# Moving the unread matmuls of self-attention: out of units two to eight, into the projections of heads

**Trace summary.** How to read it: one execution, slowest core, us unless ns; L and a number is a source line. 1 busy time by engine, 2 the same in 40 slices (tenths; PEclk the granted TensorE clock), 3 DMA queues, 4 the chain that set the end, 5 groups by cost and what they waited for, 6 DMA issues and landing times. The chain is left out here.

```text
span 1603.4 us, 28222 instructions
## 1 busy us (share of the span) xinstructions
PE 1404.6 (88%) x11139; PEld 844.6 (53%) x11141; DVE 960.6 (60%) x2415; ACT 717.7 (45%) x1484; POOL 156.9 (10%) x216
## 2 busy tenths in 40 slices
PE   5799898899889878997889887998869899997998
PEld 4444454556444544445444454445425577775676
DVE  4567465654677646756467555766554477776333
ACT  2456423232466435654266444664333466664221
POOL 1212100200012100222012110222000000000000
PEclk9989999999989998999989999899989899999999
DMA  3100001010000000000000000000010200000000
GB/s 113 65 10 2 1 1 68 30 42 1 1 21 2 1 19 21 2 1 19 1 21 2 1 18 2 21 2 0 19 54 1 107 1 1 1 1 1 1 1 14
DMA packets 5593, 27.74 MB, mean 17 GB/s; under 512 B 672, under 2 KB 3040, under 8 KB 4704
## 3 DMA queue, kind: packets, MB, share of 16 engines
q1 hardware_dynamic: 5472, 25.98, 4.4%
HBM read 25.46 MB, written 0.52 MB: 16 GB/s over the span
## 5 line engine op out<-in xcount | busy, mean ns | idle before, releaser
L652 DVE TENSOR_REDUCE minus_max<-ps 128x2 f32<-128x1024 f32 (+2 forms) x320 | 255.7, 822 | 92.7 <-PE ps L642 86.1
L980 ACT ACTIVATE scratch<-ps 128x512 f32<-128x512 f32 (+1 forms) x480 | 228.9, 531 | 159.4 <-PE ps L888 158.7
L163 PE MATMUL ps<-pick 128*128 128x512 f16 x556 | 174.9, 405 | 40.0 <-issue 14.9
L962 POOL TENSOR_SCALAR_AFFINE_SELECT scratch<-scratch 128x512 f32<-128x512 f32 x160 | 100.0, 637 | 678.4 <-ACT scratch L980 678.3
L1135 PEld LDWEIGHTS ps<-weights,hidden 128*128 128x128 f32 x1216 | 143.6, 192 | 26.7 <-issue 23.5
L888 PE MATMUL ps<-stacks 32*128 32x512 f16 (+3 forms) x640 | 146.9, 320 | 3.9 <-DVE stacks L1010 3.9
L902 PE MATMUL ps<-scratch,stacks 128*32 128x256 f32 (+2 forms) x1600 | 126.3, 397 | 22.9 <-DVE hidden L996 22.9
L1135 PE MATMUL ps<-weights,hidden 128*128 128x128 f32 x1216 | 144.2, 275 | 2.2 <-DVE hidden L1188 2.2
L1188 DVE TENSOR_TENSOR hidden<-hidden,ps 128x512 f32<-128x512 f32 x88 | 60.4, 688 | 99.0 <-ACT hidden L1168 98.5
L163 PEld LDWEIGHTS ps<-pick 128*128 128x128 f16 x556 | 51.0, 101 | 122.8 <-issue 63.0
L1168 ACT ACTIVATE hidden<-ps 128x512 f32<-128x512 f32 x88 | 52.6, 598 | 139.2 <-PE ps L1114 139.2
(11 more groups left out here) (284 smaller groups left out, 2320.2 us busy)
## 6 DMA issues: line engine op xcount, KB each, us to landing
weights<-in_l3f SPq DMA_DIRECT2D x1, 4184.0 KB, 12.5
weights<-in_l2a SPq DMA_DIRECT2D x5, 707.5 KB, 4.7
weights<-in_l1f SPq DMA_DIRECT2D x1, 3076.0 KB, 10.2
weights<-in_l2b SPq DMA_DIRECT2D x4, 768.5 KB, 4.3
weights<-in_l0f SPq DMA_DIRECT2D x1, 2756.0 KB, 9.7
weights<-in_l3x SPq DMA_DIRECT2D x1, 2126.0 KB, 8.1
weights<-in_l0x SPq DMA_DIRECT2D x1, 2114.0 KB, 10.7
weights<-in_l2f SPq DMA_DIRECT2D x1, 1616.5 KB, 6.7
```

The lines of the kernel that those rows point to most:

```text
L163: core.nc.tensor.matmul(core.ps[:, SPIN_BANK, :] if bank is None else bank, left, right, start=True, stop=True)
L652: return core.nc.vector.tensor_reduce(core.minus_max[:, u % 2, i, first:first + HROWS + 1:HROWS], banks[:, :, 0:(i + 1) * P], AX.X, ALU.ma ...
L962: nc.gpsimd.affine_select(diagonal, diagonal, pattern=[[0, HPC], [1, P]], compare_op=ALU.is_ge, fill=0.0, base=0, channel_multiplier=-1).t ...
L980: nc.scalar.activation(core.head_probs[:, (u % 2) * HPC + k % HPC, at:at + w], ring_bank(place_of_tile(n))[:, 0:w], ACT.Exp, scale=float(H ...
```

**Timings so far.**

| | before |
|---|---|
| time, median of 3 runs | 1605.22 us (1603.49 to 1607.79) |
| profiled execution: its time / its span | 1605.26 us / 1603.4 us |
| PE (TensorE matmul) busy | 1404.6 us, 88% |
| DVE (VectorE) busy | 960.6 us, 60% |
| ACT (ScalarE) busy | 717.7 us, 45% |
| POOL (GpSimd) busy | 156.9 us, 10% |
| mean granted TensorE clock | 0.957 |
| unread matmuls (L163) | 556, 405 ns mean |

**Task.**

```python
        def sdpa(q, k, v, bias):
            scale = q.shape[-1] ** (-0.5)
            s = jnp.einsum('bhqd,bhkd->bhqk', q, k) * scale + bias
            p = jax.nn.softmax(s, axis=-1)
            return jnp.einsum('bhqk,bhkd->bhqd', p, v)
...
            for l in range(N_LAYERS):
                h = rmsnorm(x, n1[l])
                qkv = h @ Wqkv[l].T + bqkv[l]
                q, k, v = jnp.split(qkv, 3, axis=-1)
                q = apply_rope(split_heads(q, H), cos, sin)
                k = apply_rope(split_heads(k, H), cos, sin)
                v = split_heads(v, H)
                o = merge_heads(sdpa(q, k, v, causal_bias)) @ Wo[l].T + bo[l]
                x = x + o
```

**Modification.** In `scores` the unread matmul ahead of every third tile stays in unit 0 only. `self_attention` gets two at its start. In `project_heads`, each group of row scores from the third on gets two, written to the group's own first and second bank behind the wait for these banks. The four at the end of `self_attention` and those elsewhere stay.

```diff
@@ project_heads, TensorE
                             else:
                                 pe.wait_ge(max_ready, g - 1)
+                            if g >= 2:
+                                for k in range(2):
+                                    spin(core, 1, row_banks(g)[:, k, :])
                             row_scores(core, 0, g, row_banks(g)).then_inc(rows_ready, 1)
@@ self_attention, scores(u, k)
                 emptied(place_of_tile(n))
-                if k % 3 == 1:
+                if u == 0 and k % 3 == 1:
                     spin(core, 1, ring_bank(place_of_tile(n)))
@@ self_attention, TensorE
+            spin(core, 2, ring_bank(0))
             maxima(1, 0)
             maxima(1, 1)
```

**After the run.** The edit cost 6.2% of the run time.

The kernel after takes 1704.82 us (1703.04 to 1706.35), before 1605.93 us on the same occasion: a ratio of 1.0616, 95% interval 1.0597 to 1.0635, 99 us slower.

The account below looks back on a forecast made before the run. TensorE was taken to set the pace inside a unit of self-attention. The terms -24 + 16 - 2 gave about -10 us, hence 1595 us, range 1570 to 1625 us.

Parts of the forecast that it names:

- The step that failed: Units two to eight of self-attention: value matmuls and transposes hold the clock at full speed without unread matmuls; no loss counted.
- The gain: Self-attention units two to eight: removing four unread matmuls gains 0.7 us of 1.28 us per unit, 24 us over 35 units.
- The added matmuls: Projections and start of self-attention: 60 unread matmuls add 14 us, two at each start about 2 us over all calls.
- more dense columns ahead of that place may shorten the dip: Clock dip around the start of self-attention: added matmuls may shorten it, gaining 0 to 10 us, likeliest 2.
- The prediction's strongest rival: Units two to eight: clock rises later or falls again; a third running 4 us longer gives about 1640 us; slower 0.30.

**Why the prediction was wrong.**

The prediction was 1595 us, range 1570 to 1625, and the kernel took 1704.82 us, 99 us more than before.

- **The main cause is TensorE's clock.** Without the unread matmuls of units two to eight it falls to 0.50 inside these units and returns late: about 433 us at half rate in the profiled execution, before about 138 us. A unit takes 8.95 us at full clock and up to 13.86 us at half, and 19 of the 30 that were timed took over 12 us. With that removal alone the kernel took 1664.47 us, ratio 1.0348 (1.0312 to 1.0384).
- **The step that failed** was "I expect the value matmuls and the transposes to hold the clock at full speed without the unread ones", a loss put at nothing. Nothing in the trace of before showed such a unit. The place is known now: in the second call of the kernel after, the clock fell at 527 us, where the first value matmul of a unit comes after a stretch without value matmuls and a wait of 0.96 us for VectorE. All eight falls inside units lie at such a place. Of the four unread matmuls of a unit, two stand in its first half, which has value matmuls, and two in the second. With the second two kept and the first two gone, the kernel took 1601.44 us, ratio 0.9951 (0.9919 to 0.9983); with the first two kept and the second two gone, 1650.67 us, ratio 1.0293 (1.0224 to 1.0362).
- **The gain was sized rightly.** Of the queue time of these four I took 0.7 us per unit as gained; at full clock it is 9.59 - 8.95 = 0.64 us. It belongs to the two in the first half: without them alone a unit took 8.95 us, without the other two alone 9.60 us. Only seven of the 30 collected it.
- **The added matmuls** were put at 16 us of queue time (14 us in the projections, 2 us at the start of self-attention), and the parts of the calls that hold them grew by 14.1 us. The step "more dense columns ahead of that place may shorten the dip" failed. The dip, in which the clock stands at 0.50 around the start of self-attention, came later in each of the five calls; it was shorter in one (6.8 us for 10.2), as long in three, and 44 us for 14 in one. With the additions alone it was shorter in two calls, but lasted 41 us in two others, before 14 us, and the kernel took 1639.92 us, ratio 1.0207 (1.0184 to 1.0229). The two ratios add up to 5.6% of the 6.2%; the rest wasn't taken apart.
- **The prediction's strongest rival** was that the clock rises later or falls again in units two to eight. It named the mechanism and its price (4 us for a unit at half rate; measured 13.86 - 9.59 = 4.3 us) but gave it a third of the units and 1640 us. More than half were hit, the tail of every call with them (22.3 us over five calls).
- That the loss would be only a late return from the dip at the start of a call isn't so: with the unread matmuls of unit two kept as well, the clock still fell behind recovered units, and four runs gave 1622.42 to 1681.88 us.
- The Trainium skill, "TensorE: Matmul & The Clock Gate", Part 1, says that the gate has only two settings, half and full rate. The trace agrees: stretches read 0.50 or 1.00 unless an edge lies in them. The Trainium skill, "TensorE: Matmul & The Clock Gate", "HAM oscillation", explains falls by long waits of the engine. The trace doesn't bear this out for the falls inside units of the kernel after: there was no wait over 0.97 us ahead of them, and TensorE was busy for 2.9 us and more of the 4 us before each.
- **Open:** what in an unread matmul holds the clock. With 32 rows read in place of 128 in units two to eight, the kernel took 1611.68 us, ratio 0.9997 (0.996 to 1.0033), so the whole height of the array isn't needed for most of the effect. Why a first dip lasts 14 us in one call and 41 us in another of the same execution isn't known either. The added matmuls are not the only way to a long one: it lasted 41 us in one call with the narrow matmuls and 38 us in one with the second two kept, where nothing was added.

**What to carry to other kernels.**

Before removing work that only fills TensorE's queue, ask what the granted clock does in a stretch of the same kernel that lacks it, and price a unit at half rate (here 13.86 us against 8.95 us) beside the queue time that is gained. Try the removal place by place: of four filler matmuls per unit two cost 0.64 us, and kept alone they left the kernel 2.9% slower; the other two, kept alone, held most of the clock (mean 0.942, with all four 0.957) at no visible cost. Filler put ahead of a dip may only delay it: read where the dip lies afterwards and how long it lasts, not only whether the filler is there.

**What was not expected of the hardware.**

The clock stays at half rate under an engine that hardly idles: 480 to 484 us of the kernel after shows TensorE busy for 4.00 of 4.00 us at 0.50, and the dip around it lasted 44 us. Of two calls with the same instructions one can run at 8.95 us per unit once it has left its first dip, and the next at 13.4 to 13.9 us: with the removal alone the fourth call took 110.4 us and the fifth 139.2 us. Unread matmuls that read 32 rows held the clock nearly as well as those of 128 rows (mean 0.938 against 0.957) and took less of the queue: units of 9.09 us.
